# A gated cross-attention and expert kernel: order of the setup, and the context's rope moved into the first heads

## The diff under test

- The identity is loaded first, then x, then head 0's weights, and the context behind them. x and the context are laid out in advance so that each partition reads one contiguous stretch.
- The layer norm runs in two halves of four batches. Head 0's weight split on ScalarE stands between the splits of the two halves of x, and q of head 0 stands right behind the transposes of x.
- The rope of the context works in place in `kvr`, VectorE on batches 0 and 1, GpSimd on 2 to 7 (before: 0 to 2 and 3 to 7).
- Transposes and splits of the context's batches stand inside heads 0 to 2 of the first quad, through `bank_m`, at the places that `SPLITS` names. `kvr_lo` is made batch by batch.
- The four quads are written out by a Python loop in place of the hardware loop.
- `u_hi` and `u_lo` become four tiles each; two of the pairs lie over the context's setup memory, and `xn` lies where `kvT` comes later.

```diff
-            for c in range(4):
-                sp.dma_start(acc[:, 2 * c:2 * c + 2, :], io["x"].rearrange("(b s) d -> s b d", s=S)[:, 2 * c:2 * c + 2, :]).then_inc(x_loaded[c], 16)
+            sp.dma_start(ident[:], io["ident"]).then_inc(ident_loaded, 16)
+            for c in range(4):
+                sp.dma_start(acc[:, 2 * c:2 * c + 2, :], io["x"][:, 2 * c:2 * c + 2, :]).then_inc(x_loaded[c], 16)
+            load_head(0, 0)
...
-            sp.dma_start(kv_raw[:].rearrange("p (b c) d -> p b c d", c=LC),
-                         io["ctx"].rearrange("b (c p) d -> p b c d", p=LP)).then_inc(kv_loaded, 16)
-            sp.dma_start(ident[:], io["ident"]).then_inc(ident_loaded, 16)
-            load_head(0, 0)
+            sp.dma_start(kvr[:], io["ctx"]).then_inc(kv_loaded, 16)
...
 POOL
-            rope_context(nc.gpsimd, 1)
-            with pool.Fori(0, NQ) as j:
+            for j in range(NQ):
                 low_part(HQ * j, 0)
+                if j == 0:
+                    pool.wait_ge(setup_T, B)
...
+                    rope_context(nc.gpsimd, 1, (2, 3))
                 low_part(HQ * j + 1, 1)
...
                     if k + 2 < HQ:
+                        if j == 0:
+                            rope_context(nc.gpsimd, 1, (2 * k + 4, 2 * k + 5))
                         low_part(HQ * j + k + 2, k % 2)
 ACT
+                        if j == 0 and (k, c + 1) in SPLITS:
+                            split_context(SPLITS[k, c + 1])
 DVE
+                if j == 0:
+                    dve.wait_ge(kv_loaded, 48)
+                    rope_context(nc.vector, 0, (0, 1))
+                    dve.wait_ge(const_loaded, 32)
+                    dve.wait_ge(tanh_ready, 1)
                 m_low(0)
                 q_low(0)
 PE
+            def turn_context(k, slot):
+                b = SPLITS[k, slot]
                 wait_roped(pe, b)
+                pe.wait_ge(m_ready, k + 1)
+                if b:
+                    pe.wait_ge(setup_lo, B + b)
                 for c in range(LC):
+                    last = nc.tensor.transpose(bank_m[:, c * LP:(c + 1) * LP], kvr[:, LC * b + c, :], ident[0:LP, 0:LP])
                 last.then_inc(setup_T, 1)
...
+SPLITS = {(0, 1): 0, (0, 2): 1, (1, 0): 2, (1, 1): 3, (1, 2): 4, (2, 0): 5, (2, 1): 6, (2, 2): 7}
```

More of the change, by code:

```diff
@@ L59, in build_attention @@
         kvr_lo = sb("kvr_lo", [LP, B * LC, DC], F32R)
+        normed = ExitStack()
+        xn = normed.enter_context(nc.sbuf_tensor("xn", [S, B, D], F32))
+        normed.close()
         kvT_hi = sb("kvT_hi", [P, B, LE], F32R)
@@ L80, in build_attention, with query_pair @@
         wc_lo = sb("wc_lo", [P, 2, DQ], F32R)
+        m_hi = sb("m_hi", [P, HQ, D], F32R)
+        m_lo = sb("m_lo", [P, HQ, D], F32R)
+        nmax = sb("nmax", [S, HQ])
+        rowsum = sb("rowsum", [S, HQ])
+        rinv = sb("rinv", [S, HQ])
+        u_hi, u_lo = [], []
+        def query_pair(k):
+            u_hi.append(sb(f"u_hi{k}", [P, B * S], F32R))
+            u_lo.append(sb(f"u_lo{k}", [P, B * S], F32R))
+        query_pair(0)
+        query_pair(1)
         setup = ExitStack()
-        xn = setup.enter_context(nc.sbuf_tensor("xn", [S, B, D], F32))
         kvr = setup.enter_context(nc.sbuf_tensor("kvr", [LP, B * LC, DC], F32))
-        kv_raw = setup.enter_context(nc.sbuf_tensor("kv_raw", [LP, B * LC, DC], F32))
-        kv_rot = setup.enter_context(nc.sbuf_tensor("kv_rot", [LP, B * LC, DC], F32))
+        kv_rot = [setup.enter_context(nc.sbuf_tensor(f"kv_rot{i}", [LP, LC, DC], F32)) for i in range(2)]
         cos_k = setup.enter_context(nc.sbuf_tensor("cos_k", [LP, LC, DC], F32))
@@ L90, in build_attention @@
         setup.close()
[L92 to L98, removed]
+        query_pair(2)
+        query_pair(3)
         probs = sb("probs", [S, HQ, L])
@@ L174, in score_bank, with rope_context @@
             return bank_b[(HQ * b + hh + 1) % 3]
-        ROPE = [(0, 1, 2), (3, 4, 5, 6, 7)]
-        KV_ORDER = (3, 4, 5, 6, 0, 1, 2, 7)
-        def rope_context(engine, kind):
+        ROPE = [(0, 1), (2, 3, 4, 5, 6, 7)]
+        def rope_context(engine, kind, batches):
             half = DC // 2
-            for n, b in enumerate(ROPE[kind]):
+            rot = kv_rot[kind]
+            for b in batches:
+                n = ROPE[kind].index(b)
                 at = slice(LC * b, LC * (b + 1))
-                engine.tensor_tensor(kv_rot[:, at, 0:half], kv_raw[:, at, half:DC], sin_k[:, :, 0:half], ALU.mult).then_inc(rope_step[kind], 1)
-                engine.tensor_tensor(kv_rot[:, at, half:DC], kv_raw[:, at, 0:half], sin_k[:, :, half:DC], ALU.mult).then_inc(rope_step[kind], 1)
-                engine.tensor_tensor(kvr[:, at, :], kv_raw[:, at, :], cos_k[:], ALU.mult).then_inc(rope_step[kind], 1)
+                if n:
+                    engine.wait_ge(kvr_ready[kind], n)
+                engine.tensor_tensor(rot[:, :, 0:half], kvr[:, at, half:DC], sin_k[:, :, 0:half], ALU.mult).then_inc(rope_step[kind], 1)
+                engine.tensor_tensor(rot[:, :, half:DC], kvr[:, at, 0:half], sin_k[:, :, half:DC], ALU.mult).then_inc(rope_step[kind], 1)
+                engine.wait_ge(rope_step[kind], 3 * n + 2)
+                engine.tensor_tensor(kvr[:, at, :], kvr[:, at, :], cos_k[:], ALU.mult).then_inc(rope_step[kind], 1)
                 engine.wait_ge(rope_step[kind], 3 * n + 3)
-                engine.tensor_tensor(kvr[:, at, :], kvr[:, at, :], kv_rot[:, at, :], ALU.add).then_inc(kvr_ready[kind], 1)
+                engine.tensor_tensor(kvr[:, at, :], kvr[:, at, :], rot[:], ALU.add).then_inc(kvr_ready[kind], 1)
+        SPLITS = {(0, 1): 0, (0, 2): 1, (1, 0): 2, (1, 1): 3, (1, 2): 4, (2, 0): 5, (2, 1): 6, (2, 2): 7}
         def wait_roped(engine, b):
@@ L217, in _ @@
             load_head(1, 1)
[L218 to L224, removed]
+            for h in range(2, H):
+                sp.wait_ge(w_ready, 2 * (h - 2) + 2)
+                sp.sem_inc(w_slot_free, 1)
+                sp.wait_ge(gm_done, h - 1)
+                load_head(h, h % 2)
         @block.gpsimd
         def _(pool):
-            pool.memset(kvT_hi[:, :, L:LE].bitcast(F32), 0.0).then_inc(pad_ready, 1)
-            pool.memset(kvT_lo[:, :, L:LE].bitcast(F32), 0.0).then_inc(pad_ready, 1)
             def low_part(h, s):
@@ L236, in low_part @@
                 pool.tensor_tensor(wc_lo[:, s], wc_raw[:, s], wc_hi[:, s].bitcast(F32), ALU.subtract).then_inc(w_ready, 1)
-            pool.wait_ge(kv_loaded, 48)
-            rope_context(nc.gpsimd, 1)
-            pool.wait_ge(const_loaded, 32)
-            with pool.Fori(0, NQ) as j:
+            for j in range(NQ):
                 low_part(HQ * j, 0)
+                if j == 0:
+                    pool.wait_ge(setup_T, B)
+                    pool.memset(kvT_hi[:, :, L:LE].bitcast(F32), 0.0).then_inc(pad_ready, 1)
+                    pool.memset(kvT_lo[:, :, L:LE].bitcast(F32), 0.0).then_inc(pad_ready, 1)
+                    pool.wait_ge(kv_loaded, 48)
+                    rope_context(nc.gpsimd, 1, (2, 3))
+                    pool.wait_ge(const_loaded, 32)
                 low_part(HQ * j + 1, 1)
@@ L260, in _, with split_x @@
         def _(act):
-            act.wait_ge(gate_loaded, 32)
-            nc.scalar.activation(ffn_gate[:], ffn_gate[:], ACT.Tanh)
-            nc.scalar.activation(tanh_gate[:], gate_col[:], ACT.Tanh).then_inc(tanh_ready, 1)
             act.wait_ge(eps_ready, 1)
-            act.wait_ge(mv_ready, B)
-            nc.scalar.activation(rstd[:], mean_var[:, :, 1], ACT.Sqrt, bias=eps_col[0:S]).then_inc(std_ready, 1)
-            for n in range(B):
+            for half in range(2):
+                act.wait_ge(mv_ready, B // 2 * (half + 1))
+                some = slice(B // 2 * half, B // 2 * (half + 1))
+                nc.scalar.activation(rstd[:, some], mean_var[:, some, 1], ACT.Sqrt, bias=eps_col[0:S]).then_inc(std_ready, 1)
+            def split_x(n):
                 act.wait_ge(setup_T, n + 1)
@@ L271, in _, with split_context @@
                                      ACT.Copy).then_inc(setup_hi, 1)
-            for n, b in enumerate(KV_ORDER, B):
+            def split_context(b):
                 at = slice(LC * b, LC * (b + 1))
@@ L275, in _ @@
                 nc.scalar.activation(kvr_hi[:, at, :], kvr[:, at, :], ACT.Copy).then_inc(kvr_hi_ready, 1)
-                act.wait_ge(setup_T, n + 1)
-                nc.scalar.activation(kvT_hi[:, b, 0:L], bank_b[n % 3][:, 0:L], ACT.Copy).then_inc(setup_hi, 1)
-            with act.Fori(0, NQ) as j:
+                act.wait_ge(setup_T, B + b + 1)
+                nc.scalar.activation(kvT_hi[:, b, 0:L], bank_m[:, 0:L], ACT.Copy).then_inc(setup_hi, 1)
+            for j in range(NQ):
                 def g_and_m(k):
@@ L290, in q_high @@
                     for c in range(2):
+                        if c and j == 0 and (k, 0) in SPLITS:
+                            split_context(SPLITS[k, 0])
                         act.wait_ge(q_done, 2 * (HQ * j + k) + c + 1)
```

(75 more changed lines are left out.)

## The computation

```python
q_hk  = (layernorm(x) @ Wq.T).reshape(B, S, H, K)            # 16 heads of 128
q_big = rope(einsum('bshk,hkq->bshq', q_hk, w_kc_q))         # 384 latents
kv_r  = rope(ctx)                                            # 8 x 375 x 128
q_r   = einsum('bshq,hqr->bhsr', q_big, W_qr)
k_r   = einsum('bld,hdr->bhlr', kv_r, W_kr)
attn  = softmax(einsum('bhsr,bhlr->bhsl', q_r, k_r))
ctx_c = einsum('bhsl,bld->bhsd', attn, kv_r)
x = x + tanh(g_xattn) * (project with w_kc_kv, then Wo)
x = x + tanh(g_ffn) * experts(layernorm(x))                  # 8 experts, top 4
```

## Where the time went without the edit

| | before |
|---|---|
| median of 3 executions | 1476.38 us (1473.71 to 1477.04) |
| span of the profiled execution | 1475.4 us (a time of its own for it is not listed; the three above are 1473.71, 1477.04 and 1476.38) |
| mean granted TensorE clock | 0.934 |
| TensorE busy (matmul) | 1281.9 us, 87% |
| VectorE busy | 710.8 us, 48% |
| ScalarE busy | 649.2 us, 44% |
| GpSimd busy | 377.5 us, 26% |

### One profiled run, no edit

One profiled execution on the slowest core, in us unless ns is written; L12 is line 12 of the kernel. 1 busy time (PEld: TensorE's weight loads), 2 busy tenths in 40 slices (PEclk: granted clock), 3 DMA queues, 4 the chain that ended last, 5 costly groups with the idle time before them and its releaser, 6 DMA issues.

```text
span 1475.4 us, 19444 instructions
## 1 busy us (share of the span) xinstructions
PE 1281.9 (87%) x6060; PEld 1056.9 (72%) x6061; DVE 710.8 (48%) x1280; ACT 649.2 (44%) x1246; POOL 377.5 (26%) x356
## 2 busy tenths in 40 slices
PE   1698999999899989759989979879669999796994
PEld 1566876787587758638878869669469788695883
DVE  4777647756774776454324424333224433342441
ACT  2566556646665665224334333333234433332441
POOL 2655345426543644210110011101101110111011
PEclk9699999999999999759999989989879999898997
DMA  6120011002000000532442434434414533344242
GB/s 163 43 58 1 1 52 50 0 1 75 25 0 27 25 0 0 185 125 72 128 104 94 136 76 129 111 66 133 116 46 143 131 114 115 74 130 117 73 123 36
DMA packets 47373, 114.33 MB, mean 77 GB/s; under 512 B 6063, under 2 KB 15953, under 8 KB 47169
## 3 DMA queue, kind: packets, MB, share of 16 engines
q1 hardware_dynamic: 39681, 94.23, 20.5%
q0 software_dynamic: 7488, 17.83, 6.5%
HBM read 97.88 MB, written 14.16 MB: 76 GB/s over the span
## 4 chain that ended last, share of the span: by engine, by line
PE 49%; issue 7%; DVE 1%; POOL 1%; DMA 1%; ACTq 0%; ACT 0%; SPq 0%; DVEq 0%; POOLq 0%
PE bank_h L32 12%; PE bank_h L33 11%; PE bank_h L34 11%; PE bank_y L34 4%; PE bank_y L33 4%; PE bank_y L32 4%; PE bank_t L1181 2%; PE bank_t L1191 1%; PE bank_t L1151 1%; PE bank_h L1158 0%; POOL out_x L908 0%; DMA iota<-in_iota 0%; DMA xg<-xn_rows,idx_next 0%; PE bank_t L1198 0%; POOL xg L899 0%
## 5 line engine op out<-in xcount | busy, mean ns | idle before, releaser
L1122 DVE TENSOR_TENSOR h_lo<-h_full,h_hi 128x448 fp32r<-128x448 f32 (+3 forms) x128 | 82.2, 642 | 422.6 <-ACT h_hi L962 422.5
L961 ACT ACTIVATE h_full<-bank_h 128x448 f32<-128x448 f32 (+3 forms) x128 | 71.6, 559 | 308.1 <-PE bank_h L34 308.0
L32 PE MATMUL bank_h<-h_hi,w_hi 128*128 128x448 f32 (+3 forms) x512 | 193.2, 377 | 0.0
L33 PE MATMUL bank_h<-h_lo,w_hi 128*128 128x448 f32 (+3 forms) x512 | 190.5, 372 | 0.0
L34 PE MATMUL bank_h<-h_hi,w_lo 128*128 128x448 f32 (+3 forms) x512 | 190.4, 372 | 0.0
L1047 DVE TENSOR_TENSOR w_lo<-raw,w_hi 128x1024 fp32r<-128x1024 f32 x128 | 156.1, 1225 | 33.4 <-ACT w_hi L935 33.4
L32 PE MATMUL bank_h<-xT_hi,w_hi 128*128 128x448 f32 (+3 forms) x256 | 106.4, 416 | 70.3 <-issue 70.3
L899 POOL DMA_INDIRECT xg<-xn_rows,idx_next x36 | 38.4, 1065 | 417.4 <-DVE idx_next L1071 409.1
L935 ACT ACTIVATE w_hi<-raw 128x1024 fp32r<-128x1024 f32 x132 | 139.3, 1061 | 0.0
L250 POOL TENSOR_TENSOR turned<-turned,sin_q 128x448 f32<-128x448 f32 x96 | 120.1, 1267 | 71.2 <-ACT turned L331 71.2
L257 POOL TENSOR_TENSOR probs<-probs,rinv 112x375 f32<-112x375 f32 x128 | 103.5, 811 | 133.0 <-DVE rinv L439 133.0
(11 more groups left out here) (211 smaller groups left out, 2693.8 us busy)
## 6 DMA issues: line engine op xcount, KB each, us to landing
raw<-in_units SPq DMA_DIRECT2D x132, 512.0 KB, 3.5
wq_raw<-in_wq SPq DMA_DIRECT2D x16, 256.0 KB, 2.7
wo<-in_wo SPq DMA_DIRECT2D x16, 256.0 KB, 2.7
wc_raw<-in_wc SPq DMA_DIRECT2D x16, 192.0 KB, 2.7
acc<-in_x SPq DMA_DIRECT2D x4, 448.0 KB, 6.0
out_x<-acc SPq DMA_DIRECT2D x1, 1792.0 KB, 12.4
xn_rows<-xn SPq DMA_DIRECT2D x1, 1792.0 KB, 15.7
wqr<-in_wqr SPq DMA_DIRECT2D x16, 96.0 KB, 2.9
```

The source lines that it names most:

```text
L32: mm(out, lhs_hi, rhs_hi, start=first, stop=False)
L33: mm(out, lhs_hi, rhs_lo, start=False, stop=False)
L961: nc.scalar.activation(h_full[:, m % 2, 0:width], bank_h[m % 3][:, 0:width], ACT.Silu)
L1122: v.tensor_tensor(h_lo[m // FK][:, m % FK, 0:width], h_full[:, m % 2, 0:width], h_hi[m // FK][:, m % FK, 0:width].bitcast(F32), ALU.subtra ...
```

## Expected

The prediction took the kernel as bound first by loads and a serial setup, then by TensorE. Its terms, 30 - 2 - 6 - 6 + 3, or 19 us gained, gave 1457 us, 8 in 10 between 1446 and 1466.

## Measured

Change in run time: +0.45%.

The changed kernel takes 1483.03 us (median of 4, 1482.88 to 1484.84) against 1476.71 us (median of 4, 1473.71 to 1478.18): ratio 1.0045, 95% interval 1.0033 to 1.0057. It is slower by 6.3 us, where 19 us less were forecast. The profiled execution has a span of 1481.2 us (before 1475.4) at a mean granted TensorE clock of 0.934 (before 0.934).

A forecast was written before the change was run, and what follows sets the result against it.

The forecast's parts named there:

- the written-out quads: Four quads of heads: the unrolled loop should return about 1 us per seam, 3 us in the sum.
- a danger only at the quads themselves: Seams between quads: fetching the unrolled code stalls the engines at each quad, part of the rival's 40 us lost.
- the early start: Setup: identity and head 0's weights issued ahead of the context put the first q matmul at 27 us, about 30 earlier.
- what the heads give back: First quad's heads: 2 us later latents in head 0, 6 us of transposes, another 6 us of TensorE waits.
- The failed step: Heads: ScalarE and VectorE have 6 to 7 us idle each but stand between latents and rope, so 6 us of waits.
- the prediction's 12 us: Heads: eight batches of context transposes on TensorE, 6 us in the sum, plus 6 us of TensorE waits.
- The rival that was named: GpSimd's six-batch rope limits three heads, code fetch stalls each quad: 30 us gained, 40 lost, 1486 us; slower 0.03.

The follow-up runs named there:

- the second shift: Kernel before, with 189 filler instructions on TensorE while it waits for the identity, to move the expert loop's head: 1487.58 us against 1476.98 us, ratio 1.0082.

## Review

### Why the prediction was wrong

The kernel became 6.3 us slower (1483.03 against 1476.71 us) where 1457 us were forecast. Two things did that, and the first turned the sign.

- **Not in the sum: the seams of the expert loop. This is the main cause of the outcome.** The change writes the four quads out in place of a hardware loop, which moves all later code. The prediction credited the written-out quads with 3 us, saw a danger only at the quads themselves, as fetching of unrolled code, and put the experts, whose source is the same, at nothing without a reason. TensorE's idle time ahead of each expert's first matmul rose from 70.3 to 86.0 us in total over 8 experts. At five of the seven branches back to the head of the expert loop the sequencer stood still for 3.1 to 4.4 us in the middle of the six instructions of that head, and in each stop one more transfer of 16,384 bytes of code came in. With 67 filler instructions on TensorE, run in the idle time ahead of its first transpose, the changed kernel took 1467.96 us, 0.57% faster than the kernel before (ratio 0.9943, 0.9924 to 0.9963), with 72.1 us at the seams; 189 fillers in the unchanged kernel slowed it to 1487.58 us, with 82.9 us at the seams. So it is where the loop's head lies in the program: moving that alone took back 13.9 of the 15.7 us.
- **Right: the early start.** The prediction put head 0's first q matmul at 27 us, about 30 us earlier; it ran at 25.43 us, 32.1 us earlier.
- **Mis-sized: what the heads give back.** The prediction charged 2 us for VectorE's rope ahead of head 0's low part of q, 6 us of transposes and 6 us of waits, 14 us in all. Heads 0 to 2 gave back 26.3 us (8.0, 8.1 and 10.2; with the loop's head shifted and the same work in these heads 25.6). In head 0 the context landed at 30.7 us, not at 26, and from the first q matmul to the first latent matmul 13.6 us went by where 6.65 us had been enough: 6.9 us lost, not 2. VectorE's rope of its two batches took 6.9 us there (30.67 to 37.6), since GpSimd ran its own rope at the same time; with GpSimd's left out it took 3.6 us. The trace of before already had such a batch on VectorE beside GpSimd, 3.9 us long (36.29 to 40.15).
- **The failed step in it** is the sentence that ScalarE and VectorE have 6 to 7 us idle per head, so that 6 us of waits were enough. Its numbers were misread: the window of 19.0 us that they come from is longer than a head of 15.5 us, in which VectorE was idle for 4.5 us and ScalarE for 4.9 (and GpSimd busy for 9.68, not 11.97). And it counts work against idle time and does not look at what is ready at the place where the work was put. Between the two halves of q a transpose needs the batch's rope from GpSimd and the head's m_lo (the low part of the weight product m, read from the bank that the transpose writes), which VectorE makes only behind the whole rope of the latents of the head before. TensorE stopped there for 4.8 and 3.8 us, and worked at half clock afterwards (matmuls of 0.57 us in place of 0.37). With GpSimd's rope left out, heads 1 and 2 still took 22.7 and 23.0 us, and the stop was then for m_lo, 3.7 us. With the same transposes moved into the latents of the same heads, and all work kept, these heads took 18.5 us each, where they had taken 23.6 and 24.3, and the kernel, its loop's head shifted, 1455.07 us. What is left, 3.0 us a head over the 15.5 us of before, is less than the 4.5 us that the prediction's 12 us for eight batches of transposes and their waits come to for three.
- **The rival that was named**, GpSimd as the limit in three heads and stalls at each quad, was half right: without GpSimd's rope the second quad started 8.5 us earlier, 4.3 of them in head 0, where VectorE's rope runs beside it; but with the transposes moved, GpSimd was busy for 17.4 of 17.8 us of a head without delaying it. The written-out quads did not stall; the second and third ran 135.0 and 135.5 us where they had taken 136.7 and 136.5.

The sum by what was measured: 30.5 - 26.3 + 5.5 (rest of the attention, put at 3) - 15.7 (seams) is -6.0 us, and the spans differ by 5.8 us. With the loop's head shifted and the transposes of heads 1 and 2 moved, the same idea brings 23.5 us (1455.07 against 1478.6).

What remains open: the traces show the stop with its transfer of 16,384 bytes, and both shifts show that it follows the place of the loop's head; at which instruction a block of code ends was worked out from the program, and the second shift hit one instruction beside it. At the other two branches back, which took 0.26 and 0.22 us, the gap behind the load of the width was 0.3 us, so the stop came only with a branch back of 4.6 us or more. Of head 0's loss no run separates the late load from the rest: with both ropes left out, VectorE still stood until 30.99 us for the context, and head 0 took 19.1 us where it had taken 14.0. That writing out the loop is what shortened the later quads was not tested by itself.

### What to carry to other kernels

When a change alters the length of the program ahead of a loop, compare the time at that loop's branch back, "issue" at its first instruction, before judging the change; a few filler instructions in an idle stretch can take the loop's head off a bad place, and here they decided between slower and faster. Work put into a full engine's stream is priced by what is ready at that place in every other engine's program order, not by the idle time that those engines have in the stage. And a stop of TensorE can be paid twice: here stops of 3.8 and 4.8 us were followed by about 6 and 3 us of matmuls at half the clock.

### What the runs showed of the hardware

In the expert loop of the two kernels, a branch of TensorE's program during which a transfer of 16,384 bytes of instructions starts took 3.3 to 5.8 us (4.7 and 4.8 us for the loop's second branch back, 4.7 and 5.2 us for the branch over another width behind it), one without such a transfer 0.07 to 0.26 us. Where the sequencer then stopped again inside the loop's head, with one more transfer, that cost 3.1 to 4.4 us in the changed kernel and 2.8 to 3.3 us in the unchanged kernel with fillers. The Trainium skill, page "Runtime: NRT & Kernel Launch", section "Instruction fetch mechanics", says that code is fetched ahead in sequence in blocks of 16 KiB, 256 instructions, and that a taken branch outside what is held waits for a DMA; this trace agrees, with instruction transfers of 16.4 KB each (1.46 MB in 89) in the DMA queues of the changed kernel (queue and kind, packets, MB, share of 16 engines' time):

```profile
q8 instruction: 89, 1.46, 0.5%
```

By the 256 instructions that the Trainium skill gives there, and with the stop taken as the edge of a block, an estimate from the program is that the load of the width is the last instruction of its block in the changed kernel and the 67th in the kernel before; the fillers were counted from it. The same section of the Trainium skill concludes that kernels prefer full unrolling where possible; here the written-out quads behind the first ran 1.0 to 1.7 us shorter, and the loop behind them lost 15.7 us at its seams, 13.9 of them by where it came to lie.

VectorE and GpSimd slow each other where both run the rope: VectorE's last step of a batch (125x384, f32) took 1.23 us beside GpSimd's rope in the changed kernel and 0.56 us with GpSimd's left out; GpSimd's multiply of that size took 0.99 us ahead of VectorE's rope in the kernel before and 1.30 us beside it.

The load of the context, laid out in one stretch per partition, was issued in 0.34 us; in its old layout its own issue took 1.18 us, and the identity's right behind it 18.52 us. The data came no sooner: the rope started at 30.67 us, before at 28.84 us, with the load issued at 8.64 and before at 4.46 us.

TensorE's granted clock was 1.00 in heads 1 and 2 of the kernel before and of the kernel with the transposes in the latents, and 0.77 to 0.93 in heads 0 to 2 of the changed kernel, with their stops of 3.8 to 6.9 us. In the changed kernel, matmuls right behind the stop that ended at 54.7 us took 0.57 us, at a granted clock of 0.50 (1.2 GHz) from 54.7 to 57.5 us, and 0.37 us at 1.00 (2.4 GHz) from 57.6 us on.
